# Taking the second projection's row statistics in the attention, unrolling it, and filling and loading ahead

### What does this kernel compute?

```python
h = jnp.maximum(_layernorm(x, axis=-1), 0.0)
x = x + softmax((h @ W_Q) @ (h @ W_K).T * adj / sqrt(512)) @ (h @ W_V)      # "x1" in the kernel
h = jnp.maximum(_layernorm(x, axis=-1), 0.0)
for k in range(8):                                                         # heads of 64
    feats = h @ kernels[k]
    a_s, a_n = feats @ attn_self[k], feats @ attn_neigh[k]
    diff = a_s[:, None] - a_n[None, :]
    dense = jnp.exp(-(diff * diff)) * (adj > 0)
    dense = dense / (dense.sum(axis=1, keepdims=True) + EPS)
    outs.append(dense @ feats + biases[k])
return x + relu(concatenate(outs))
```

### What was edited?

The statistics of x1 are taken by VectorE in `attend`, right after it adds x1, and kept in SBUF. The graph side of `project_rows` becomes `graph_rows`, unrolled over 32 blocks: it makes the scale and shift of all blocks at once from the kept moments, loads x1 into four buffers ahead of the weights, and TensorE transposes block b + 1 before it multiplies block b. The constant rows of `terms` are filled at the start of that stage rather than in `distance_terms`. `st` and `terms` are laid out with the block as the innermost dimension. `distance_terms` issues the first four adjacency loads of `aggregate` and one Exp of a single column ahead of its own work.

```diff
             # attend, VectorE, after x1_out is added
+                    dve.bn_stats(stats[:, :], x1_out[:, :]).then_inc(stat_step, 1)
...
+                    dve.bn_aggr(mv[:, :], stats[:, :]).then_inc(stat_step, 1)
...
+                    dve.tensor_copy(res["moments"][:, bass.ds(2 * a.number, 2)], mv[:, :]).then_inc(stat_step, 1)
+def graph_rows(nc, ident, st, terms, res):
...
+        def _(sp):
+            for b in range(BLOCKS):
+                if b >= XS:
+                    sp.wait_ge(h_ready, b - XS + 1)
+                sp.dma_start(xin[:, b % XS, :], x_rows[b]).then_inc(x_loaded[b % XS], 16)
+                if b == 1:
+                    sp.dma_start(wk1[:, :, :], res["w_dram"].rearrange("(t p) n -> p t n", p=P)).then_inc(w_loaded, 16)
...
+        def _(act):
...
+            normalize(0)
+            normalize(1)
+            copy_hT(0)
+            for b in range(BLOCKS):
+                if b + 2 < BLOCKS:
+                    normalize(b + 2)
+                if b + 1 < BLOCKS:
+                    copy_hT(b + 1)
+                copy_feats(b)
...
+        def _(dve):
+            dve.tensor_scalar(var[:, :], moments[:, :, 1], LN_EPS, None, ALU.add).then_inc(var_ready, 1)
...
+            dve.tensor_scalar(corr[:, :], vrr[:, :], -0.5, 1.5, ALU.mult, ALU.add).then_inc(norm_step, 1)
...
+        def _(pe):
...
+            turn(0)
+            pe.wait_ge(w_loaded, 16)
+            for b in range(BLOCKS):
+                if b + 1 < BLOCKS:
+                    turn(b + 1)
+                pe.wait_ge(hT_copied, b + 1)
+                if b >= 2:
+                    pe.wait_ge(feats_copied, b - 1)
+                for t in range(DT):
+                    mm = pe.matmul(psY[b % 2][:, :], hT[:, b % 2, t * P:(t + 1) * P], wk1[:, t, :],
+                                   start=(t == 0), stop=(t == DT - 1))
+                mm.then_inc(y_ready, 1)
...
+        def _(pool):
+            pool.memset(terms[:, :, :, ROWS_USED:PIECE_ROWS, :], 0.0).then_inc(filled, 1)
+            for side, at in enumerate((NEAR_ONES, FAR_ONES)):
+                for row in at:
+                    pool.memset(terms[:, side, :, row, :], 1.0).then_inc(filled, 1)
...
 def distance_terms
-        terms = sb("terms", [P, 2, COLS, PIECE_ROWS], F16)
...
-            pool.memset(terms[:, :, :, ROWS_USED:PIECE_ROWS], 0.0).then_inc(filled, 1)
-            for side, at in ((S, NEAR_ONES), (T, FAR_ONES)):
-                for row in at:
-                    pool.memset(rows(side, row), 1.0).then_inc(filled, 1)
+        @block.sync
+        def _(sp):
+            for pair in range(ADJ_SLOTS):
+                sp.dma_start(res["adj_tile"][:, pair, :, :], res["adjT_view"][0, :, 2 * pair:2 * pair + 2, :]
+                             ).then_inc(res["adj_loaded"][pair], 16)
...
-            act.wait_ge(filled, 1 + len(NEAR_ONES) + len(FAR_ONES))
+            act.activation(warm[:, :], ones[:, 0:1], ACT.Exp).then_inc(warmed, 1)
...
                     mm = pe.transpose(psX[i % 4][:, j * P:(j + 1) * P],
-                                      terms[:, side, first:first + GH, :].rearrange("p a r -> p (a r)"), ident_half[:, :])
+                                      terms[:, side, group * GH:(group + 1) * GH, :, part * SPAN + j
+                                            ].rearrange("p a r -> p (a r)"), ident_half[:, :])
...
 program
+            with nc.sbuf_tensor("st", [P, 2, HEADS, BLOCKS], F32) as st, \
+                    nc.sbuf_tensor("terms", [P, 2, HEADS, PIECE_ROWS, BLOCKS], F16) as terms:
+                graph_rows(nc, ident, st, terms, res)
+                distance_terms(nc, ident, st, terms, res)
```

More of the change, by code:

```diff
@@ L50 @@
 ROWS_USED = 18
+NEAR_ONES, FAR_ONES = (1, 4, 6, 10, 15), (0, 3, 5, 9, 14)
 UNIT_TOP = 64.0
-QUERY, GRAPH = "query", "graph"
+MC = CHUNK
+ADJ_SLOTS = 4
 class RowBlock:
@@ L228, in _, with project_rows @@
             dve.wait_ge(parts_step, 4)
-def project_rows(nc, kind, ident, rows, weights, res):
-    query = kind == QUERY
+def project_rows(nc, ident, rows, weights, res):
     with ExitStack() as stack:
-        sb, ps, sem = open_allocator(nc, stack, kind[0] + "_")
+        sb, ps, sem = open_allocator(nc, stack, "q_")
         xin = sb("xin", [P, 2, D])
@@ L253, in project_rows @@
         norm_ready, h_ready = sem("norm_ready"), sem("h_ready")
-        hT_ready, hT_copied, y_ready = sem("hT_ready"), sem("hT_copied"), sem("y_ready")
+        hT_ready, y_ready = sem("hT_ready"), sem("y_ready")
         stored = [sem("stored0"), sem("stored1")]
[L256 to L278, removed]
+        gtop = sb("gtop", [P, 1])
+        gunit = sb("gunit", [P, 1])
+        ginv = sb("ginv", [P, 1])
+        gs = sb("gs", [P, D])
+        gT = sb("gT", [P, 2, 2, D], F16)
+        hT = sb("hT", [P, 2, 2, D], F16)
+        hT_kept = sem("hT_kept")
+        psG = ps("psG")
+        psV = [ps("psV0"), ps("psV1")]
+        v_ready, v_high, v_low = sem("v_ready"), sem("v_high"), sem("v_low")
+        held_v = sem("held_v")
+        g_step = sem("g_step")
+        gs_ready, gT_ready = sem("gs_ready"), sem("gT_ready")
+        gT_high, gT_low = sem("gT_high"), sem("gT_low")
+        hT_high, hT_low = sem("hT_high"), sem("hT_low")
         held, held_store = sem("held"), sem("held_store")
@@ L284, in _ @@
         def _(sp):
[L285 to L288, removed]
             def step(at):
@@ L305, in step @@
                     act.wait_ge(hT_ready, a.number + 1)
[L306 to L312, removed]
+                    ge(act, v_ready, a.number - 1)
+                    ge(act, hT_kept, 2 * (a.number - 1))
+                    act.activation(hT[:, a.parity, 0, :], psT[a.parity][:, :], ACT.Copy).then_inc(hT_high, 1)
+                if z:
                     act.wait_ge(v_ready, z.number + 1)
@@ L325, in step @@
                                    scale=rstd[:, b.parity:b.parity + 1]).then_inc(h_ready, 1)
-                if z and query:
+                if z:
                     act.wait_ge(gT_ready, z.number + 1)
@@ L366, in step @@
                     mm.then_inc(gT_ready, 1)
-                if a and query:
+                if a:
                     ge(pe, gs_ready, a.number - 1)
                     product(psY, a, weights, y_ready)
[L370 to L376, removed]
             pipeline(pe, step, 2)
@@ L393, in step @@
                     pool.dma_start(res["g_dram"][z.number], gT[:, z.parity, :, :]).then_inc(stored[z.parity], 16)
[L394 to L401, removed]
-            pipeline(pool, step, 2)
[L404 to L408, removed]
+            pipeline(pool, step, 2)
+            pool.wait_ge(hT_kept, 2 * BLOCKS)
+            pool.wait_ge(v_low, BLOCKS)
+            for s in stored:
+                pool.wait_ge(s, 16 * BLOCKS // 2)
         @block.vector
@@ L471, in split_g @@
                                   ALU.subtract).then_inc(gT_low, 1)
[L473 to L487, removed]
             def step(at):
@@ L498, in step @@
                     norm(b)
-                if z and not query:
-                    attention_terms(z)
-                if z and query:
+                if z:
                     split_v(z)
@@ L528, in attend @@
         psU = [ps("psU0"), ps("psU1")]
+        stats = sb("stats", [P, 6])
+        mv = sb("mv", [P, 2])
+        stat_step = sem("stat_step")
         x_loaded, x1_stored = sem("x_loaded"), sem("x1_stored")
@@ new lines, in step, with normalize, copy_hT, copy_feats @@
+                    hold(dve, held)
+                    dve.bn_aggr(mv[:, :], stats[:, :]).then_inc(stat_step, 1)
+                    dve.wait_ge(stat_step, 3 * a.number + 2)
+                    dve.tensor_copy(res["moments"][:, bass.ds(2 * a.number, 2)], mv[:, :]).then_inc(stat_step, 1)
+            pipeline(dve, step, 1)
+            dve.wait_ge(stat_step, 3 * BLOCKS)
+def graph_rows(nc, ident, st, terms, res):
+    XS = 4
+    with ExitStack() as stack:
+        sb, ps, sem = open_allocator(nc, stack, "g_")
+        wk1 = sb("wk1", [P, DT, D])
+        asn = sb("asn", [P, 2, D])
+        xin = sb("xin", [P, XS, D])
+        h = sb("h", [P, 2, D])
+        hT = sb("hT", [P, 2, D])
+        prod_self = sb("prod_self", [P, D])
+        prod_neigh = sb("prod_neigh", [P, 2, D])
+        var, std, r0 = sb("var", [P, BLOCKS]), sb("std", [P, BLOCKS]), sb("r0", [P, BLOCKS])
+        vr, vrr, corr = sb("vr", [P, BLOCKS]), sb("vrr", [P, BLOCKS]), sb("corr", [P, BLOCKS])
+        rstd, shift = sb("rstd", [P, BLOCKS]), sb("shift", [P, BLOCKS])
+        psT = [ps("psT0"), ps("psT1")]
+        psY = [ps("psY0"), ps("psY1")]
+        x_loaded = [sem(f"x_loaded{i}") for i in range(XS)]
+        w_loaded, a_loaded = sem("w_loaded"), sem("a_loaded")
+        var_ready, std_ready, norm_step = sem("var_ready"), sem("std_ready"), sem("norm_step")
+        h_ready, hT_ready, hT_copied = sem("h_ready"), sem("hT_ready"), sem("hT_copied")
+        y_ready, feats_copied = sem("y_ready"), sem("feats_copied")
```

(141 more changed lines are left out.)

38 lines of the change are left out of this document (16 added, 22 removed).

### What does the profiler show before the change?

One profiled execution on the slowest core, in us unless ns is written; L12 is line 12 of the kernel. 1 busy time (PEld: TensorE's weight loads), 2 busy tenths in 40 slices (PEclk: granted clock), 3 DMA queues, 4 the chain that ended last, 5 costly groups with the idle time before them and its releaser, 6 DMA issues. The chain is left out here.

```text
span 3552.7 us, 47623 instructions
## 1 busy us (share of the span) xinstructions
PE 3280.2 (92%) x17548; PEld 1288.2 (36%) x17548; DVE 2162.2 (61%) x2812; ACT 1558.9 (44%) x1705; POOL 568.1 (16%) x694
## 2 busy tenths in 40 slices
PE   5888999999999999999786699999999999999998
PEld 2443555555455554554333222222222222222222
DVE  5883332222322322322277888888898888888887
ACT  2332111111111111111133677777777777777775
POOL 1220000000000000000034222222222222222222
PEclk8998999999999999999899899999999999999999
DMA  2222222222122222221111689999999999999987
GB/s 80 74 71 93 62 65 65 65 65 62 62 65 65 65 65 61 63 65 56 39 50 33 155 204 209 210 216 212 216 218 205 214 210 213 215 210 210 218 206 163
DMA packets 180803, 452.45 MB, mean 127 GB/s; under 512 B 17024, under 2 KB 17024, under 8 KB 180672
## 3 DMA queue, kind: packets, MB, share of 16 engines
q0 software_dynamic: 75856, 218.40, 30.6%
q1 hardware_dynamic: 104816, 232.29, 21.0%
HBM read 249.30 MB, written 25.17 MB: 77 GB/s over the span
## 5 line engine op out<-in xcount | busy, mean ns | idle before, releaser
L997 ACT ACTIVATE w_w<-w_psD,neg_unit 128x1024 f32<-128x1024 f32 x1024 | 1085.2, 1111 | 414.4 <-PE w_psD L1102 318.7
L1023 DVE SCALAR_TENSOR_TENSOR w_w<-w_adj,w_w 128x2048 f32<-128x2048 f32 x512 | 1159.3, 2285 | 82.5 <-ACT w_w L997 77.8
L1116 PE MATMUL w_psO<-w_w,feats 128*64 128x512 f32 x4096 | 993.0, 606 | 0.0
L589 PE MATMUL a_psS<-hT_hi,a_gT 128*128 128x512 f16 x2048 | 653.0, 381 | 10.5 <-DMA a_gT<-g_dram 10.5
L623 ACT ACTIVATE a_pT_hi<-a_psT 128x512 f16<-128x512 f32 x256 | 153.0, 598 | 1035.5 <-PE a_psT L580 1035.5
L968 POOL DMA_DIRECT2D w_partial<-w_w x416 | 356.7, 858 | 952.4 <-DMA w_partial<-w_w 755.8
L656 DVE CUSTOM_DVE_ANT_0 a_scores<-a_psS,a_adj,a_row_scale 128x512 f32<-128x512 f32 x256 | 192.3, 751 | 354.6 <-PE a_psS L589 341.7
L670 DVE SCALAR_TENSOR_TENSOR a_mean<-a_psU,a_recip,v_unit 128x512 f32<-128x512 f32 x32 | 24.0, 750 | 627.5 <-issue 607.8
L1116 PEld LDWEIGHTS w_psO<-w_w,feats 128*64 128x64 f32 x4096 | 248.8, 136 | 398.3 <-issue 386.1
L589 PE MATMUL a_psS<-hT_lo,a_gT 128*128 128x512 f16 x1024 | 389.9, 381 | 0.0
L600 PE MATMUL a_psU<-v_hi,a_pT_lo 128*128 128x512 f16 x1024 | 388.1, 379 | 0.0
(11 more groups left out here) (172 smaller groups left out, 2259.5 us busy)
## 6 DMA issues: line engine op xcount, KB each, us to landing
w_adj<-adjT SPq DMA_DIRECT2D x256, 512.0 KB, 5.2
w_partial<-w_w POOLq DMA_DIRECT2D x224, 512.0 KB, 5.6
a_adj<-adj SPq DMA_DIRECT2D x128, 512.0 KB, 3.6
w_partial<-w_w POOLq DMA_DIRECT2D x224, 256.0 KB, 5.8
q_xin<-x SPq DMA_DIRECT2D x32, 256.0 KB, 2.7
g_dram<-q_gT POOLq DMA_DIRECT2D x32, 256.0 KB, 2.3
a_gT<-g_dram SPq DMA_DIRECT2D x32, 256.0 KB, 3.7
a_x_in<-x POOLq DMA_DIRECT2D x32, 256.0 KB, 3.0
```

What stands on the lines that cost most here:

```text
L589: mm = pe.matmul(psS[c % 2][:, :], gT[:, b.parity, g, t * P:(t + 1) * P], res[hT][:, t, c * TPC:(c + 1) * TPC, :], start=(i == 0), stop=(i ...
L997: act.activation(w[:, slot, 2 * i:2 * i + 2, :], psD[i][:, :].rearrange("p (a m) -> p a m", a=2), ACT.Exp, scale=res["neg_unit"][:, :]).th ...
L1023: dve.scalar_tensor_tensor(out=w[:, slot, :, :], in0=adj[:, pair % AS, g % 2, :].unsqueeze(1).broadcast_to([P, GH, MC]), scalar=0.0, in1=w ...
L1116: mm = pe.matmul(psO[pair][F * i:F * i + F, :], feats[:, k, F * head:F * head + F], w[:, slot, 2 * pair + i, :], start=(k == 0), stop=(k = ...
```

### What were the times without the change?

| what | before |
|---|---|
| median of 3 runs | 3554.19 us |
| the profiled execution: its time, its span | 3554.3 us, 3552.7 us |
| TensorE busy over the span | 3280.2 us (92%) |
| VectorE, ScalarE, GpSimd busy | 2162.2, 1558.9, 568.1 us |
| attention's last x1 block added on VectorE | 1749.79 us |
| first load issued in the graph projection | 1759.09 us |
| first operation of the distance terms | 1940.72 us |
| first operation of the aggregation | 1982.75 us |

### Faster or slower?

| kernel | median | lowest to highest | runs |
|---|---|---|---|
| before | 3555.02 us | 3554.13 to 3557.15 | 4 |
| changed | 3496.65 us | 3495.35 to 3497.69 | 4 |

A forecast was written before the change was run, and what follows sets the result against it. The prediction placed the change between two long stages bounded by TensorE, with the second projection a serial ring of transpose, copy and product. It summed 3554 - 34 - 2 - 14 - 1 = 3503 us, range 3492 to 3523.

The forecast's parts named there:

- With transposes a block ahead the copy is ready; TensorE is left with its own 4.14 us.: Second projection's product loop: transposing one block ahead removes TensorE's wait for ScalarE's copy, leaving 4.14 of 5.21 us per block.
- the 34 us: Second projection: gain forecast from removing TensorE's wait for the copy, 32 x 1.07 us.
- the wait of 1.07 us before a product: Second projection: part of each block's 5.21 us in which TensorE waits for ScalarE's copy of the transposed block.
- VectorE's three passes keep up: Second projection: VectorE's three passes over 512 columns take some 2 us, so they do not limit TensorE.
- 5.21 - 1.07: Second projection: time between successive blocks' first products less the wait for the copy, giving TensorE's own 4.14 us.
- The start of the projection, 2 us.: Projection start: x1 loaded first and moments ready, against 16.63 us of waiting; only 2 us credited, as weights are still needed.
- The moments taken in the attention, 0.: Attention: moments add about 1.1 us of VectorE work per block, off TensorE's path, so 0 us.
- The fills, 14 us.: Distance terms: filling earlier cuts two VectorE operations of 5.48 and 9.57 us to about 0.4 each, 14 us off.
- The layout, 0.: Distance terms: writes in runs of 32 bring transposes some 6 us sooner; TensorE's strided reads give those 6 us back.
- the strided price of GpSimd's writes, 4.4 ns per element: Distance terms: ten strided memsets of 256 took 11.27 us; at that price 128 transposes would take 72 us instead of 9.
- the slower outcome that the prediction named, 3560 us: Distance terms: TensorE's strided reads cost as much as the strided fills, giving 3560 us; chance of slower 0.04.
- The prefetches into the aggregation, 1 us.: Aggregation start: early loads gain only 1 us, as the first product waits on three rounds of Exp, not the adjacency.

### Why the time was right and several steps to it were wrong

The time was forecast at 3503 us (3492 to 3523) and came out at 3496.65. That it came so near is in part luck: the projection gave 6.5 us more than forecast and the layout 6.1, while the last attention block and the aggregation took back 5.6 that were not forecast.

**The main cause.** 38.4 of the 58.4 us come from the projection's pace, 5.10 to 3.86 us per block. Two rings held it at nearly the same length, and the change cut both. A ring is a chain of waits that comes back to its start once per block. The one that set the pace runs through VectorE: statistics, ScalarE's root, scale and shift, the sums, then the next block's statistics, while TensorE waits for the normalized block. The other, close under it, runs through TensorE: transposes, ScalarE's copy, product. With the transposes ahead alone, the kernel before took 3552.18 us (4.97 us per block, and in the steady part no faster than before); with the loop unrolled besides, 3545.24 (4.74). With the statistics moved and the loop unrolled, but the transposes in turn, it took 3527.95 (4.79); with all of the change but the statistics made in the projection, 3533.41 (5.07). Only with both rings cut and the loop unrolled does it reach 3.86, where TensorE waits for nothing. Whether the loop must be unrolled once both rings are cut was not tried.

**"With transposes a block ahead the copy is ready; TensorE is left with its own 4.14 us."** The change as a whole did that, and the 34 us were near the 38.4, but the reason was half of it. The prediction read the wait of 1.07 us before a product as TensorE's ring alone. Yet in the kernel before, ScalarE's program takes the root for a later block ahead of the copy, and the root waits for VectorE's variance. Timeline of the kernel before (TensorE and ScalarE):

```profile
1906.38 0.60 PE L356 MATMUL g_psT<-ident,g_h 128*128 128x128 f32 x4
...
1907.31 0.20 ACT L303 ACTIVATE g_std<-g_var 128x1 f32<-128x1 f32 x1 [3.13 <-DVE g_var L422]
1907.42 0.58 ACT L311 ACTIVATE g_hT<-g_psT 128x512 f32<-128x512 f32 x1
```

Over the whole stage ScalarE waited 98.8 us for that variance and 7.8 for the transposes. The copy starts 1.04 us after the transposes here; with the statistics moved and the transposes in turn it started 0.64 us after them, and the wait was 0.69. Behind it lay a second wait, for the normalized block, which shows as 1.13 us once the transposes are ahead. I credited all of it to the transposes and named the statistics only for the start. That VectorE's three passes keep up held (it waits 1.86 us per block in the changed kernel), but only because the statistics were gone. The size was low too: TensorE's own part is 3.86 us. The profile gives four transposes 0.60 us with their drain, but the next product starts 0.44 us after they do when it has nothing to wait for; that overlap was not in 5.21 - 1.07.

**The start of the projection, 2 us.** Loading x1 first and having its moments gave 4.1. One small VectorE operation, on the variance, was indeed held by the fills, 6.07 us, but with the fills moved away the weights landed last and only 0.9 us more was to be had.

**The moments taken in the attention, 0.** True in all blocks but the last: 44.93 us per block both before and after. In the last there are no scores to multiply, so TensorE waits for VectorE's splits, and the moments stand ahead of them: 2.96 us of waiting instead of 1.37, then a clock at the lower level; 31.94 us instead of 28.35. With the moments one step later, 28.44.

**The fills, 14 us.** The scaled sums were ready 17.8 us after the distance terms began, now 3.5: 14.3 us. With the fills put back into the distance terms, in the new layout, VectorE's product on the diagonal took 5.47 us again instead of 0.29, and the scaled sums were ready after 8.9 us. So 5.4 of the 14.3 hang on the place of the fills; the other 8.9 went with the new layout even where the fills stayed, as the ten short fills took 2.94 us instead of 11.27. The Trainium skill, SBUF — State Buffer, section "SBUF: two separate sides", says that VectorE and GpSimd share a pair of ports under an exclusive lock that is held for a whole instruction, against VectorE operations in a two-port mode, or with two SBUF inputs when GpSimd's operation reads SBUF. The runs fit that, though no trace shows which mode an operation ran in: 5.47 us beside a memset of 6.15, and a one-column product of two inputs at 1.17 us beside GpSimd's product of 1.27.

**The layout, 0.** I took 6 us as gained by the writes and gave them all back for TensorE's reads at a stride of 64 bytes. The writes gave 6.8. The transposes, which do the reads, took 0.7 longer, and part of that is the clock: they spent 4.4 us at a granted clock of 0.50 here and 2.8 before. In two other runs with the new layout, at 3.1 us of it, they took 0.2 longer. So the strided price of GpSimd's writes, 4.4 ns per element, did not carry over to TensorE, whose weight loads of terms went from 108 to 156 ns. No single term missed by more (6.1 us), and the slower outcome that the prediction named, 3560 us, rested on that price. The layout was not tried by itself.

**The prefetches into the aggregation, 1 us.** The first product on the features came 9.13 us after the aggregation began instead of 9.69, and some steps later the lead was gone (16.22 and 16.14 us to the same product on TensorE). The whole aggregation took 1571.96 us instead of 1569.95; but it took 1571.5 in a run without the prefetches and 1569.5 in one with them, so that difference cannot be put down to the change.

### What carries over to other kernels?

When a wait is taken away, look at what the same engine would wait for next: two rings of nearly equal length must be cut together, and cutting one alone can look worthless (2.7 us for the order of the transposes, of 38 for both). Price an added operation at the edge of a pipeline as well as in its middle, since the last pass lacks the work that hides it. Keep GpSimd's long memsets away from VectorE's short operations on a critical chain, and lay tiles out so that writes run along the innermost dimension.

### What did the runs show of the hardware?

Ten memsets of 256 float16 took 11.27 us at a stride of 64 bytes and 2.68 us in runs of 32. TensorE's weight loads of 128 by 128, reading at the same stride, paid only 48 ns each (108 to 156 in the mean, 98 to 151 at a granted clock of 1.00). The Trainium skill, SBUF — State Buffer, section "Specifications (TRN2)", states lines of 16 bytes and a penalty for each access that goes to a new one; both directions show a cost here, of very different size.

Not every VectorE operation is held by a fill: in the kernel before, operations of one column took 0.15 us while memsets ran, and in the changed kernel one over 32 columns took 0.18 us during the ten short fills, while another over 32 columns waited 6.07 us for the long one. What decides between these was not tried.

A wait of 2.96 us on TensorE, after steady work, was followed by a granted clock of 0.66 and then 0.50 in the next stretches of 4 us; one of 1.37 or 1.47 us was followed by 1.00.

GpSimd's product over 512 columns took 1.77 to 1.83 us where VectorE's product began within 0.05 us of it, and 1.27 us in the steady part of the run with the statistics put back, where VectorE's product began 1.4 us later.
